# Attention block on eight cores: scores and value products of the last round in runs of four steps

## The diff under test

From step 48 on, value products run in runs of four steps: in step 55 those of steps 48 to 51, in 59 those of 52 to 55, and so on, and the last four after the loop. Scores of the last round use four banks in turn (2, 4, 0, 1) in place of two, and the ring keeps bank 7 alone. The probabilities of eight steps fit in `pt`, since a step of 128 queries fills half a buffer. The third stack's "att" item moves from step 53 to 55, the first tile's Wo products of stacks one to three from steps 54, 56, 58 to 57, 58, 59, its last from 63 to 65, its transposes from 66 to 67, its router logits from 68 to 70, and the second tile's first Wo halves from 60, 64, 71 to 62, 66, 70.

```diff
@@ -178,11 +178,13 @@
 ATT_COPY = 0
 PB = 4
 
-WO_STEPS = (LAST_ROUND + 6, LAST_ROUND + 8, LAST_ROUND + 10)
-
-WO_EARLY = (LAST_ROUND + 12, LAST_ROUND + 16, LAST_ROUND + 23)
+FOUR = 4
+
+WO_STEPS = (LAST_ROUND + 9, LAST_ROUND + 10, LAST_ROUND + 11)
+
+WO_EARLY = (LAST_ROUND + 14, LAST_ROUND + 18, LAST_ROUND + 22)
 XB_STEPS = tuple(ROUND_STEP[2] + 2 * n for n in range(2, 6))
-CENTRE_STEP, WO_LAST_STEP, X2T_STEP, DOWN_STEP = LAST_ROUND + 2, LAST_ROUND + 15, LAST_ROUND + 18, LAST_ROUND + 20
+CENTRE_STEP, WO_LAST_STEP, X2T_STEP, DOWN_STEP = LAST_ROUND + 2, LAST_ROUND + 17, LAST_ROUND + 19, LAST_ROUND + 22
 
 
 def width(p):
@@ -231,10 +233,10 @@
             at = upto
         assert at == len(items)
     for o in range(NO):
-        p = LAST_STEP[o] + OUT_LAG
+        p = LAST_STEP[o] + (OUT_LAG if LAST_STEP[o] < LAST_ROUND else FOUR + 2)
         (after_step[p] if p < NS else tail).append(("out", o))
     for a, (t, i0, i1) in enumerate(ATTS):
-        p = max(LAST_STEP[o] for o in range(NO) if att_of(o) == a) + AT_LAG
+        p = max(LAST_STEP[o] for o in range(NO) if att_of(o) == a) + (AT_LAG if t < NT - 2 else 2 * FOUR)
         (after_step[p] if p < NS else tail).append(("att", a))
     return after_proj, after_step, tail
 
@@ -252,6 +254,23 @@
 RING_BANKS = (0, 1, 7)
 RING = len(RING_BANKS)
 ST_BANK = 2
+
+FIRST_LATE = min(AT[x] for p in range(LAST_ROUND, NS) for x in AFTER_STEP[p])
+RING_BANK = {x: RING_BANKS[AT[x] % RING] if AT[x] < FIRST_LATE else RING_BANKS[-1] for x in RING_ITEMS}
+
+
+def score_bank(p):
+    return ST_BANK + 2 * (p % 2) if p < LAST_ROUND else (2, 4, 0, 1)[p % FOUR]
+
+
+def probs_from(p):
+
+    return 0 if p < LAST_ROUND else p // PB % 2 * P
+
+
+def last_in_bank(bank, k):
+
+    return next((x for x in reversed(RING_ITEMS[:k]) if RING_BANK[x] == bank), None)
 LATE_BANK = 3
 
 X2T_BANKS = ((3, 3), (2, 4))
@@ -595,7 +614,7 @@
                 if DIAG[p]:
 
                     pool.wait_ge(s_exp, p + 1)
-                    blk = pt[0:OWN, p % PB, :, 0:OWN]
+                    blk = pt[0:OWN, p % PB, :, probs_from(p):probs_from(p) + OWN]
                     pool.affine_select(out=blk, in_=blk, compare_op=ALU.is_ge, fill=0.0, base=0,
                                        pattern=[[0, HG], [1, OWN]], channel_multiplier=-1).then_inc(s_mask, 1)
                 if p == WO_LAST_STEP:
@@ -705,15 +724,17 @@
                 if a == 0:
                     act.wait_ge(s_small, SMALL)
                 act.wait_ge(s_filled, AT[x] + 1)
-                act.activation(attT[:, t, i0 * P:i1 * P], banks[:, RING_BANKS[AT[x] % RING], i0 * P:i1 * P], ACT.Identity,
+                act.activation(attT[:, t, i0 * P:i1 * P], banks[:, RING_BANK[x], i0 * P:i1 * P], ACT.Identity,
                                bias=bv_col[:, t:t + 1], scale=1.0).then_inc(s_attT, 1)
 
-            out_at = {LAST_STEP[o] + PV_LAG - 1: o for o in range(NO)}
+            out_at = {LAST_STEP[o] + (PV_LAG - 1 if LAST_STEP[o] < LAST_ROUND else FOUR): o for o in range(NO)}
             att_at = {p + ATT_COPY: x[1] for p in range(NS) for x in AFTER_STEP[p] if x[0] == "att"}
             for p in range(NS):
                 w = width(p)
                 act.wait_ge(s_st, p + 1)
-                if p >= PB:
+                if p >= LAST_ROUND + PB:
+                    act.wait_ge(s_pv, p - 2 * PB + 1)
+                elif p >= PB:
                     act.wait_ge(s_pv, p - PB + 1)
 
                 if p < LAST_ROUND:
@@ -721,8 +742,8 @@
                     src = banks[:, pair:pair + 2, :].rearrange("p a (b c) -> p a b c", b=2)[:, :, :, 0:w]
                     dst = pt[:, p % PB, :, :].rearrange("p (a b) c -> p a b c", a=2)[:, :, :, 0:w]
                 else:
-                    src = banks[:, ST_BANK + 2 * (p % 2), :].rearrange("p (a c) -> p a c", a=HG)[:, :, 0:w]
-                    dst = pt[:, p % PB, :, 0:w]
+                    src = banks[:, score_bank(p), :].rearrange("p (a c) -> p a c", a=HG)[:, :, 0:w]
+                    dst = pt[:, p % PB, :, probs_from(p):probs_from(p) + w]
                 act.activation(dst, src, ACT.Exp, scale=Q_SCALE).then_inc(s_exp, 1)
                 if p in out_at:
                     copy_out(out_at[p])
@@ -810,7 +831,7 @@
                 dve.wait_ge(s_filled, AT[x] + 1)
 
             def ring_bank(x):
-                return banks[:, RING_BANKS[AT[x] % RING], :]
+                return banks[:, RING_BANK[x], :]
 
             def unit_max(x):
 
@@ -1075,17 +1096,18 @@
 
             def ring_free(x):
 
-                k = AT[x]
-                if k >= RING:
-                    before = RING_ITEMS[k - RING]
-                    if before[0] == "att":
-                        pe.wait_ge(s_attT, before[1] + 1)
-                    else:
-                        pe.wait_ge(s_emptied, EMPTIED[before])
-                elif k == 0:
+                if AT[x] == 0:
 
                     pe.wait_ge(s_xlo, TT)
-                return banks[:, RING_BANKS[k % RING], :]
+                emptied(last_in_bank(RING_BANK[x], AT[x]))
+                return banks[:, RING_BANK[x], :]
+
+            def emptied(x):
+
+                if x is not None and x[0] == "att":
+                    pe.wait_ge(s_attT, x[1] + 1)
+                elif x is not None:
+                    pe.wait_ge(s_emptied, EMPTIED[x])
 
             def stack_loaded(t):
                 for n, u in enumerate(CUTS):
@@ -1195,9 +1217,13 @@
                     pe.wait_ge(s_rows[(0, 1, 1, 3)[t]], 16 * 2)
                 if p == LAST_ROUND + TPC:
                     pe.wait_ge(s_mrow, 16 * MROWS * len(ROWSETS))
-                if p >= 2:
+                pair = score_bank(p)
+                if p >= LAST_ROUND + FOUR:
+                    pe.wait_ge(s_exp, p - FOUR + 1)
+                elif p >= LAST_ROUND + 2:
+                    emptied(last_in_bank(pair, FIRST_LATE))
+                elif p >= 2:
                     pe.wait_ge(s_exp, p - 1)
-                pair = ST_BANK + 2 * (p % 2)
                 for a in range(HG):
                     j = (g * HG + a) % HT
                     if p < LAST_ROUND:
@@ -1220,7 +1246,7 @@
                 for a in range(HG):
                     c = (g * HG + a) * VW
                     m = pe.matmul(banks[a * SLOT:(a + 1) * SLOT, O_BANK, q0:q1], vg_flat[:, kb, c:c + SLOT],
-                                  pt[:, p % PB, a, 0:q1 - q0], start=(p == FIRST_STEP[o]), stop=(p == LAST_STEP[o]))
+                                  pt[:, p % PB, a, probs_from(p):probs_from(p) + q1 - q0], start=(p == FIRST_STEP[o]), stop=(p == LAST_STEP[o]))
                 m.then_inc(s_pv, 1)
 
             def project_out(i, k, h=None):
@@ -1292,7 +1318,15 @@
                         else:
                             pe.wait_ge(s_r1, CUTS.index(u) + 1)
                 scores_T(p)
-                if p % 2 == 0:
+                if p >= LAST_ROUND:
+                    fill_all(items)
+                    if p == LAST_ROUND + 1:
+                        pv(p - 3)
+                        pv(p - 2)
+                    elif p >= LAST_ROUND + 2 * FOUR - 1 and p % FOUR == FOUR - 1:
+                        for n in range(p - 2 * FOUR + 1, p - FOUR + 1):
+                            pv(n)
+                elif p % 2 == 0:
                     fill_all(items)
                 else:
                     fill_all(items[:len(items) // 2])
@@ -1315,7 +1349,7 @@
                     transpose_x2(0)
                 if p == DOWN_STEP:
                     router_logits(0)
-            for p in range(NS - 2, NS):
+            for p in range(NS - FOUR, NS):
                 pv(p)
 
             pe.wait_ge(s_exp, NS)
```

## The computation

```python
def _L0_attn_ref(x, Wq, bq, Wk, bk, Wv, bv, Wo, bo):
    ...
    scores = jnp.einsum('bhqd,bhkd->bhqk', q, k) / math.sqrt(hd)
    causal = jnp.tril(jnp.ones((l, l), bool))
    scores = jnp.where(causal, scores, -jnp.inf)
    att = jax.nn.softmax(scores, axis=-1)
    out = jnp.einsum('bhqk,bhkd->bhqd', att, v)
    out = out.transpose(0, 2, 1, 3).reshape(b, l, d)
    return out @ Wo.T + bo
...
x = x + _L0_attn_ref(_layernorm(x, axis=-1), ...)
x = x + _L0_ffn_ref(_layernorm(x, axis=-1), ...)
```

## Where the time went without the edit

| what | value |
|---|---|
| time, median of 3 runs | 155.75 us (155.65 to 156.29) |
| the profiled execution's own time | 154.68 us |
| its span on the slowest core (3) | 153.0 us |
| TensorE busy in the span | 142.5 us, 93% |
| ScalarE busy in the span | 79.6 us, 52% |
| last round and surroundings, 118.90 to 141.60 us | 22.70 us long: TensorE busy 22.59, ScalarE 15.15, VectorE 7.55, GpSimd 6.82 |
| first scores of the last round (step 48) start | 120.77 us |
| scores of its fifth step (52) start | 123.44 us |
| copy of the third stack's attention to `attT` on ScalarE | 0.49 us, at 124.89 us |
| transpose of the last output starts | 141.26 us |
| granted TensorE clock of every core | 1.000 |

### Profiler output for the unedited kernel

One profiled execution on the slowest core, in us unless ns is written; L12 is line 12 of the kernel. 1 busy time (PEld: TensorE's weight loads), 2 busy tenths in 40 slices (PEclk: granted clock), 3 DMA queues, 4 the chain that ended last, 5 costly groups with the idle time before them and its releaser, 6 DMA issues.

```text
span 153.0 us, 3999 instructions; the slowest of 8 cores (151.9 to 153.0 us)
## 1 busy us (share of the span) xinstructions
PE 142.5 (93%) x1527; PEld 102.9 (67%) x1527; DVE 102.3 (67%) x294; ACT 79.6 (52%) x153; POOL 57.5 (38%) x126
## 2 busy tenths in 40 slices
PE   4967998999999999999989899989899999999992
PEld 4956886888657586576446667666566676687771
DVE  4679596314498985977899687788889531153553
ACT  3056978853113153222267668767756875584220
POOL 4466974996002231601454332323332440313010
PEclk9999999999999999999999999999999999999999
DMA  4999766556997318955455553004000000000003
GB/s 151 163 322 337 247 200 172 160 160 103 256 242 188 91 50 221 253 64 59 122 154 155 122 103 138 4 1 147 0 5 1 5 7 0 4 0 2 4 0 137
DMA packets 16137, 17.40 MB, mean 114 GB/s; under 512 B 2862, under 2 KB 12590, under 8 KB 15862
## 3 DMA queue, kind: packets, MB, share of 16 engines
q1 hardware_dynamic: 16118, 17.14, 43.5%
HBM read 7.93 MB, written 0.52 MB: 55 GB/s over the span
## 4 chain that ended last, share of the span: by engine, by line
PE 69%; DVE 13%; DMA 6%; ACT 6%; issue 2%; SPq 1%; POOL 1%; DVEq 0%; ACTq 0%
PE banks L1173 12%; PE banks L1207 11%; PE banks L1222 9%; PE banks L1177 9%; PE banks L1110 6%; PE banks L1233 5%; PE banks L1105 5%; DMA ks<-in_x 5%; PE banks L1180 4%; ACT pt L726 2%; PE banks L1127 2%; DMA qs<-mt 2%; DVE junk L825 1%; DVE rest L920 1%; ACT split L641 1%
## 5 line engine op out<-in xcount | busy, mean ns | idle before, releaser
L726 ACT ACTIVATE pt<-banks 128x512 f32<-128x512 f32 (+5 forms) x72 | 40.0, 598 | 16.2 <-PE banks L1207 15.9
L599 POOL TENSOR_SCALAR_AFFINE_SELECT pt<-pt 32x128 f32<-32x128 f32 x64 | 19.0, 304 | 40.2 <-ACT pt L726 39.6
L1207 PEld LDWEIGHTS banks<-qs,ks 106*128 106x128 bf16 x288 | 19.6, 98 | 9.5 <-ACT pt L726 4.3
L1207 PE MATMUL banks<-qs,ks 106*128 106x128 bf16 (+7 forms) x288 | 24.1, 220 | 1.2 <-ACT pt L726 0.6
L834 DVE CUSTOM_DVE_ANT_0 junk<-banks,strip 128x512 bf16<-128x512 f32 x32 | 21.6, 688 | 4.3 <-PE banks L1110 4.2
L1222 PE MATMUL banks<-pt,vg 128*32 128x128 f32 (+7 forms) x576 | 22.7, 276 | 0.0
L1222 PEld LDWEIGHTS banks<-pt,vg 128*32 128x32 f32 x576 | 15.0, 109 | 5.7 <-POOL pt L599 0.7
L1110 PE MATMUL banks<-ks,qs 96*128 96x512 bf16 x48 | 18.5, 390 | 0.2
L825 DVE CUSTOM_DVE_ANT_0 junk<-banks,block_strip 128x128 bf16<-128x128 f32 (+3 forms) x32 | 15.0, 487 | 3.2 <-PE banks L1105 2.9
L920 DVE SCALAR_TENSOR_TENSOR rest<-banks,bias_qk,split 128x512 f32<-128x512 f32 (+1 forms) x12 | 7.9, 660 | 13.0 <-ACT split L641 13.0
L557 POOL TENSOR_TENSOR w_lo<-ks,w_hi 128x512 fp32r<-128x512 f32 x8 | 10.4, 1302 | 15.9 <-ACT w_hi L625 15.9
(11 more groups left out here) (117 smaller groups left out, 237.2 us busy)
## 6 DMA issues: line engine op xcount, KB each, us to landing
ks<-split SPq DMA_DIRECT2D x48, 128.0 KB, 2.7
ks<-in_x SPq DMA_DIRECT2D x8, 256.0 KB, 7.4
qs<-split SPq DMA_DIRECT2D x24, 64.0 KB, 2.0
ks<-in_wk SPq DMA_DIRECT2D x4, 256.0 KB, 7.5
ks<-in_wq SPq DMA_DIRECT2D x4, 256.0 KB, 6.4
ks<-in_wv SPq DMA_DIRECT2D x1, 1024.0 KB, 9.9
wo_sb<-in_wo SPq DMA_DIRECT2D x1, 1024.0 KB, 7.8
xq_sb<-in_xq SPq DMA_DIRECT2D x2, 256.0 KB, 3.4
```

What stands on the lines that cost most here:

```text
L599: pool.affine_select(out=blk, in_=blk, compare_op=ALU.is_ge, fill=0.0, base=0, pattern=[[0, HG], [1, OWN]], channel_multiplier=-1).then_in ...
L726: act.activation(dst, src, ACT.Exp, scale=Q_SCALE).then_inc(s_exp, 1)
L1207: m = pe.matmul(dst, ks(t)[0:ROWS, j, kb * P:(kb + 1) * P], qs[0:ROWS, t, j, q0:q1], start=True, stop=True)
```

## On the chip

Change in run time: -0.37%.

| | kernel before | kernel after |
|---|---|---|
| time, median of all 20 executions of each | 156.09 us | 155.50 us |
| ratio to the kernel before, 95% interval | | 0.9963 (0.9946 to 0.9980) |
| core 0, last maxima transposed to last attention slice transposed | 21.46 us | 20.91 us |
| TensorE busy in that stretch | 21.36 us | 19.96 us |
| runs of value products that start in it | 13 | 6 |

The change makes the kernel 0.37% faster, about 0.58 us.

The account below looks back on a forecast made before the run. The prediction took TensorE to bound the last round, busy 22.59 of 22.70 us. It summed -1.5 + 0.4 + 0.4 us, stated as about -0.65 us, to 155.1 us, with a range from 154.1 to 156.1 us.

Parts of the forecast that it names:

- TensorE sets the time in the last round: Through the last round TensorE is busy 22.59 of 22.70 us, ScalarE 15.15; the gain is time off TensorE's queue less new waits.
- The constant belongs to the run and not to the step or pair: Last round's value products: most of the 0.15 us in a line through two pairs was taken as paid once per run.
- The rival outcome: Each pair of steps pays the 0.15 us: only seven times 0.09 us saved, waits about 1.0 us, 156.1 us; no chance given.
- Seven runs fewer at 0.22 us: Last round's value products start in 6 runs in place of 13, at about 0.22 us each, saving 1.5 us.
- A wait ahead of step 52: Fifth step of the last round: TensorE arrives about 122.9 us, maxima's second half lands near 123.3; some 0.4 us of wait.
- A wait in step 57: Output transpose with one ring bank waits for ScalarE's four exponentials, output copy and attention copy; an estimated 0.4 us of stall.
- The first tile's router finishes closer to the last normalisation: At the end of the kernel: no cost expected, as four steps of value products cover it.

## Review

### Why the prediction was right

The main cause, read in the stretch from the transpose of the last row maxima to that of the last attention slice (21.46 us before, 20.91 after): each time TensorE goes from full-width products (scores, transposes, Wo) to value products, which use 32 columns of the array each, and back, it loses about 0.25 us, however many steps' value products stand in the run. The change starts 6 such runs in place of 13. The constant was 0.15 to 0.16 us for runs of one, two, four and eight steps, and the products ahead of a run took 0.09 us more (0.32 in place of 0.23 us for the same four score matmuls). With runs of one step in the kernel before, 11 more runs cost 2.98 us, 0.27 us each. With the value products put back into pairs of steps in the changed kernel, and its four score banks and later places kept, the stretch grew by 0.96 us. The Trainium skill, TensorEngine Tiling (Array Packing), section Key Properties, says that "Changing tiling mode (not just tile) drains the TensorE"; the trace agrees in so far as the changes cost time, 0.25 us for the way there and back; that this time is a drain no row shows.

The forecast was 155.1 us, 0.65 us less than before; the measured ratio of 0.9963 is 0.58 us less. The terms of the forecast (-1.5, +0.4 and +0.4 us) add up to -0.7 us and not to -0.65. Step by step:

- TensorE sets the time in the last round, so that work and waits in its queue count in full. Right: filling its two waits took 1.13 us off the same stretch.
- The constant belongs to the run and not to the step or pair. This was assumed, not read, as the trace before had only pairs in the last round. Right, by the four lengths measured. The rival outcome, 156.1 us if the constant is paid by each pair of steps, fell with it.
- Seven runs fewer at 0.22 us, 1.5 us in all. The price was too low: 0.25 us, so 1.75 us. The forecast took only part of the 0.15 us for the run; all of it belongs there.
- A wait ahead of step 52, the fifth of the round, for the second half of the maxima, 0.4 us. It was there, and longer: 0.58 us. After, the transfer landed 2.28 us after the first of the two issues (120.53 to 122.81 us), and before, at the same distance from 121.08 us, about 0.1 us ahead of its use at 123.44. So nearly all that was taken from in front of these scores, 0.52 us of value products and 0.09 us of their entry, turned into waiting.
- A wait in step 57 for the one bank left to the ring, 0.4 us. It was there for the reason given, ScalarE's order (four exponentials, output copy, attention copy), at 0.49 us.
- The first tile's router finishes closer to the last normalisation, at no cost. The cost was right, the picture not: VectorE's idle time between the two was 0.45 us before and 0.49 us after, so the router came no closer.

The sum of what was measured is -1.75 + 0.58 + 0.49, or -0.68 us. The last attention transpose comes 0.09 us later behind the Wo product ahead of it (0.79 in place of 0.70 us); it starts 0.14 us after VectorE's last normalisation ends, 0.04 us before the change, and the traces do not show why. That gives -0.59 us against -0.55 us in the trace. So the mechanism was right, but that the net came out so close was luck, as two errors cancelled: the gain was mis-sized by 0.25 us and the two waits together by 0.27 us.

The four score banks by themselves gave nothing that shows: with them and pairs of steps, the stretch took 21.87 us, more than before the change. Four banks are what makes four steps of scores in a row possible.

### What to carry to other kernels

Where products of different array shapes alternate, count the changes between shapes, take their price as the constant of a straight line through start-to-start times of runs, and lengthen the runs until something else waits. Whatever filled the time ahead of a transfer or of another engine's copy must be replaced when it is moved: here moving a Wo product into each of the two new waits took 1.13 us off the stretch and 0.95 us off the time, more than the change itself. Size such a wait by the starts of the instructions around it, as the idle column gave 0.75 us of 1.07.

### What the runs showed of the hardware

Value products that stand between score units of the row maxima (96 rows, also 32 columns of the array each) do not pay the constant in full. In the timeline of the changed kernel in the round before, core 0, two steps of 256 and 32 columns start at 116.09 us:

```profile
112.41 0.70 PE L1248 MATMUL banks<-pt,vg 128*32 128x192 f32 x16
112.92 0.46 PE L1127 MATMUL banks<-ks,qs 96*32 96x512 bf16 x8
...
115.70 0.56 PE L1127 MATMUL banks<-ks,qs 96*32 96x384 bf16 x8
116.09 0.67 PE L1248 MATMUL banks<-pt,vg 128*32 128x256 f32 x16
116.58 0.39 PE L1127 MATMUL banks<-ks,qs 96*32 96x512 bf16 x4
...
119.45 0.70 PE L1248 MATMUL banks<-pt,vg 128*32 128x192 f32 x16
120.08 0.20 PE L1141 MATMUL banks<-fold,mbx 128*64 128x32 bf16 x1
```

They take 0.49 us there, which at 1.6 to 1.7 ns a column leaves little or nothing for a constant, while 288 columns behind full-width scores (192 and 96, at 119.45) take 0.63 us. So the price goes with the change of the array's shape and not with value products as such. It does not go with the number type either: the score units and the scores are both bf16, and of the two only the scores, which use the full width, bring the constant. The run at 112.41 us has the same 192 and 96 columns with score units behind it and takes 0.51 us in place of 0.63, so most of the constant inside a run goes with what stands behind it; as the products ahead of these two runs differ too, this was not separated further.
